# Probabilities times values in 64x64 tiles, one head and half sequence each

### Which function is being tuned?

```python
q, k, v = split(layernorm(x) @ W_qkv + b_qkv)
scores = einsum('bhnqd,bhnkd->bhnqk', q, k) * SCALE
attn = softmax(where(causal, scores, -inf))        # windows of 64
out = einsum('bhnqk,bhnkd->bhnqd', attn, v)        # this product is changed
x = x + out @ W_out + b_out
```

### Which lines change?

The value product is cut into tiles of 64 rows by 64 columns: one head, one window, 17 moving columns, the even heads of both sequences to one bank and the odd heads to the other. `v_rows` replaces `v_pairs` and has no zeros. The transposition of the next `hn` and what reads it move behind the values on TensorE, behind the copy of `x1nT` on ScalarE, and behind the normalisation (`att_out`) on VectorE.

```diff
-        v_pairs = sb("v_pairs", [P, TPC, NW, 2, PAIRS, VW])
+        v_rows = sb("v_rows", [P, TPC, NW, PAIRS, VW])
...
-            sp.wait_ge(pool_const, 2)
+            sp.wait_ge(pool_const, 1)
...
-            pool.memset(v_pairs[:, :, :, :, :, :], 0.0).then_inc(pool_const, 1)
...
                 probsT_out(i, 2)
                 probsT_out(i, 3)
-                if i + 2 < NC:
-                    hT_out(i + 2, u_bank[0])
                 if i == 0:
...
                     act.wait_ge(x1nT_ps, i)
                     copy_out(u_bank[1], x1nT_of(i - 1)[0], x1nT_hi)
+                if i + 2 < NC:
+                    hT_out(i + 2, u_bank[0])
                 lay_mask(i, 2)
                 lay_mask(i, 3)
...
-            def att_out(i, t, bank):
-                o = bank[:, 0:HEADS * VW].rearrange("p (h v) -> p h v", v=VW)
-                dve.reciprocal(rsum[:, t, :], o[:, :, DH]).then_inc(rsum_sb, 1)
-                dve.wait_ge(rsum_sb, TPC * i + t + 1)
-                dve.tensor_tensor(att[:, t, :].rearrange("p (h d) -> p h d", d=DH), o[:, :, 0:DH],
-                                  rsum[:, t, :].unsqueeze(2).broadcast_to([P, HEADS, DH]),
+            def att_out(i, h, bank):
+                o = bank[:, 0:TPC * PAIRS * VW].rearrange("p (a v) -> p a v", v=VW)
+                dve.reciprocal(rsum[:, h, :], o[:, :, DH]).then_inc(rsum_sb, 1)
+                dve.wait_ge(rsum_sb, 2 * i + h + 1)
+                dve.tensor_tensor(att[:, :, :].rearrange("p t (j h d) -> p (t j) h d", h=2, d=DH)[:, :, h, :],
+                                  o[:, :, 0:DH], rsum[:, h, :].unsqueeze(2).broadcast_to([P, TPC * PAIRS, DH]),
                                   ALU.mult).then_inc(att_sb, 1)
...
                 v_out(i + 1, g_bank[1])
-                if i + 2 < NC:
-                    hT_split(i + 2, u_bank[0])
                 if i > 0:
                     dve.wait_ge(x1nT_hi, i)
                     lo_of(u_bank[1], x1nT_of(i - 1), x1nT_lo)
-                for t in range(TPC):
-                    dve.wait_ge(pv_ps, TPC * i + t + 1)
-                    att_out(i, t, O_BANKS[t])
+                dve.wait_ge(pv_ps, i + 1)
+                for h in range(2):
+                    att_out(i, h, O_BANKS[h])
+                if i + 2 < NC:
+                    hT_split(i + 2, u_bank[0])
...
-            def values(i, t, bank):
-                for j in range(NU):
-                    for k in range(KT):
-                        pair = k * NU + j
-                        for w in range(NW):
-                            at = (t * KT + k) * P + WINDOW * w
-                            last = pe.matmul(
-                                bank[WINDOW * w:WINDOW * (w + 1), pair * 2 * VW:(pair + 1) * 2 * VW],
-                                probsT[j][:, at:at + WINDOW], v_pairs[:, t, w, :, pair, :],
-                                start=True, stop=True)
+            def values(banks):
+                for t in range(TPC):
+                    for j in range(NU):
+                        for k in range(KT):
+                            pair = k * NU + j
+                            col = (t * PAIRS + pair) * VW
+                            for w in range(NW):
+                                at = (t * KT + k) * P + WINDOW * w
+                                for h in range(2):
+                                    rows = slice(WINDOW * h, WINDOW * (h + 1))
+                                    last = pe.matmul(banks[h][WINDOW * w:WINDOW * (w + 1), col:col + VW],
+                                                     probsT[j][rows, at:at + WINDOW], v_rows[rows, t, w, pair, :],
+                                                     start=True, stop=True)
                 last.then_inc(pv_ps, 1)
...
             def attention_turn(bank, i=NC - 1):
+                pe.wait_ge(att_sb, 2 * (i + 1))
                 for t in range(TPC):
-                    pe.wait_ge(att_sb, TPC * i + t + 1)
...
-                if i + 2 < NC:
-                    pe.wait_ge(hn_sb, TPC * (i + 3))
-                    pe.wait_ge(pT_sb, NU * i + 1)
-                    turn(u_bank[0], hn, hT_ps)
                 if i > 0:
                     pe.wait_ge(pT_sb, NU * i + 2)
                     pe.wait_ge(x1n_sb, TPC * i)
                     turn(u_bank[1], x1n, x1nT_ps)
                 values_wait(i)
-                values(i, 0, O_BANKS[0])
                 pe.wait_ge(vt_sb, i + 2)
-                values(i, 1, O_BANKS[1])
+                values(O_BANKS)
+                if i + 2 < NC:
+                    pe.wait_ge(hn_sb, TPC * (i + 3))
+                    turn(u_bank[0], hn, hT_ps)
...
-            values(NC - 1, 0, u_bank[1])
             pe.wait_ge(x1_sb, 7)
-            values(NC - 1, 1, g_bank[1])
+            values((u_bank[1], g_bank[1]))
```

More of the change, by code:

```diff
@@ L264, in spread_values @@
                 if c > 0:
-                    sp.wait_ge(pv_ps, TPC * c)
+                    sp.wait_ge(pv_ps, c)
                 for w in range(NW):
                     for h in range(2):
-                        sp.dma_start(v_pairs[WINDOW * h:WINDOW * (h + 1), :, w, h, :, :],
+                        sp.dma_start(v_rows[WINDOW * h:WINDOW * (h + 1), :, w, :, :],
                                      v_tok[WINDOW * w:WINDOW * (w + 1), h, :, :, :]).then_inc(vh_dma, 16)
-            sp.wait_ge(pool_const, 2)
+            sp.wait_ge(pool_const, 1)
             spread_values(0)
@@ L978, in _ @@
             norm2(6)
-            dve.wait_ge(pv_ps, 15)
+            dve.wait_ge(pv_ps, 8)
             att_out(NC - 1, 0, u_bank[1])
-            dve.wait_ge(pv_ps, 16)
             att_out(NC - 1, 1, g_bank[1])
```

### Where does the old version spend its time?

One profiled execution on the slowest core, in us unless ns is written; L12 is line 12 of the kernel. 1 busy time (PEld: TensorE's weight loads), 2 busy tenths in 40 slices (PEclk: granted clock), 3 DMA queues, 4 the chain that ended last, 5 costly groups with the idle time before them and its releaser, 6 DMA issues.

```text
span 206.2 us, 5999 instructions
## 1 busy us (share of the span) xinstructions
PE 198.6 (96%) x2417; PEld 188.5 (91%) x2417; DVE 163.1 (79%) x410; ACT 133.8 (65%) x266; POOL 85.6 (42%) x173
## 2 busy tenths in 40 slices
PE   7799998999999999999999999999999999999993
PEld 5598788999999999999998999999989999999992
DVE  1799598779679797998794994644899999998684
ACT  3557847757857958679588564245898877565520
POOL 3495864091091081373010010104789466663400
PEclk9999999999999999999999999999999999999999
DMA  6976695111111112201211200000000011020113
GB/s 181 384 250 163 182 304 161 37 42 37 38 37 36 41 40 47 60 21 35 54 29 38 46 3 0 3 0 0 0 5 0 0 54 51 3 100 3 52 54 102
DMA packets 14204, 13.89 MB, mean 67 GB/s; under 512 B 1888, under 2 KB 12768, under 8 KB 14048
## 3 DMA queue, kind: packets, MB, share of 16 engines
q1 hardware_dynamic: 13888, 13.39, 22.7%
q10 hardware_dynamic: 288, 0.12, 0.4%
HBM read 7.34 MB, written 2.10 MB: 46 GB/s over the span
## 4 chain that ended last, share of the span: by engine, by line
PE 81%; DVE 10%; ACT 3%; DMA 2%; issue 1%; DVEq 0%; SPq 0%; ACTq 0%
PE g_bank L1214 15%; PE g_bank L1199 11%; PE u_bank L1199 8%; PE u_bank L1248 6%; PE u_bank L1185 6%; PE c_bank L1214 4%; PE c_bank L1296 4%; PE o_bank L1263 4%; PE g_bank L1263 4%; PE u_bank L1239 3%; PE g_bank L1283 2%; DVE probs L812 2%; DVE rowmax L810 2%; PE u_bank L1214 2%; DMA wqkv_raw<-in_w_qkv_dram 2%; PE u_bank L1314 2%
## 5 line engine op out<-in xcount | busy, mean ns | idle before, releaser
L303 POOL TENSOR_TENSOR ve<-mv,ln_eps 128x2 f32<-128x2 f32 x16 | 3.1, 197 | 78.3 <-DVE mv L787 78.3
L493 ACT ACTIVATE probs<-probs 128x512 f32<-128x512 f32 x32 | 20.2, 630 | 17.2 <-DVE probs L812 16.7
L812 DVE TENSOR_TENSOR probs<-u_bank,rowmax 128x512 f32<-128x512 f32 x32 | 22.1, 691 | 1.1
L810 DVE TENSOR_REDUCE rowmax<-u_bank 128x8 f32<-128x512 f32 x32 | 21.6, 676 | 0.9 <-PE u_bank L1239 0.9
L501 ACT ACTIVATE probsT<-u_bank 128x512 f32<-128x512 f32 x32 | 18.5, 596 | 4.7 <-PE u_bank L1248 4.7
L1248 PE MATMUL u_bank<-first_sb,probs 128*128 128x128 f32 x128 | 18.7, 275 | 1.2 <-ACT probs L493 1.2
L1248 PEld LDWEIGHTS u_bank<-first_sb,probs 128*128 128x128 f32 x128 | 14.4, 140 | 2.2 <-ACT probs L493 1.8
L784 DVE BATCH_NORM_STATS2 bn<-x_all 128x6 f32<-128x256 f32 x32 | 12.0, 416 | 4.7 <-DMA x_all<-in_x_dram 4.4
L497 ACT ACTIVATE u_bank<-mask_full 128x512 f32<-128x512 f32 x28 | 15.2, 614 | 0.0
L1199 PE MATMUL g_bank<-hT_hi,wqkv_hi 128*128 128x256 f32 x64 | 11.5, 302 | 0.4 <-ACT hT_hi L470 0.3
L305 POOL TENSOR_TENSOR rs<-ve,minus_half 128x2 f32<-128x2 f32 x16 | 11.2, 698 | 1.3
(11 more groups left out here) (292 smaller groups left out, 618.3 us busy)
## 6 DMA issues: line engine op xcount, KB each, us to landing
v_pairs<-v_tok SPq DMA_DIRECT2D x32, 68.0 KB, 2.3
v_all<-in_ctx_dram SPq DMA_DIRECT2D x1, 2048.0 KB, 11.9
k_two<-kT SPq DMA_DIRECT2D x56, 32.0 KB, 2.0
out_dram<-x_all SPq DMA_DIRECT2D x7, 256.0 KB, 2.2
x_all<-in_x_dram SPq DMA_DIRECT2D x1, 1280.0 KB, 9.9
w_raw<-in_weights_dram SPq DMA_DIRECT2D x1, 1032.0 KB, 5.6
x_all<-in_x_dram SPq DMA_DIRECT2D x3, 256.0 KB, 4.7
wqkv_raw<-in_w_qkv_dram SPq DMA_DIRECT2D x3, 256.0 KB, 4.0
```

Of the source, the lines that this page charges most:

```text
L493: act.activation(p[:, :, :, :], p[:, :, :, :], ACT.Exp, scale=ATT_SCALE).then_inc(exp_sb, 1)
L810: dve.tensor_reduce(rowmax[:, j, :], bank, AX_X, ALU.max).then_inc(max_sb, 1)
L812: dve.tensor_tensor(probs[j][:, :, :, :].rearrange("p u h k -> p (u h) k"), bank, rowmax[:, j, :].unsqueeze(2).broadcast_to([P, TPC * KT * ...
```

### How fast was the old version?

| | |
|---|---|
| median of 3 runs | 208.04 us (207.97 to 208.07) |
| the profiled execution's own time | 208.01 us |
| its span in the trace | 206.2 us |
| TensorE (PE) busy | 198.6 us, 96% |
| VectorE (DVE) busy | 163.1 us, 79% |
| ScalarE (ACT) busy | 133.8 us, 65% |
| GpSimd (POOL) busy | 85.6 us, 42% |
| share of PE on the chain that ended last | 81% |
| granted TensorE clock | full in every slice |

### Did it help?

Change in run time: +7.3%.

The changed kernel took 223.95 us in the median of 4 runs (221.79 to 225.69), the kernel before 208.06 (207.97 to 208.26): a ratio of 1.073, 95% interval 1.065 to 1.081, or 15.9 us more. The profiled execution took 225.69 us, the longest of the four, with a span of 223.9 us and a granted clock of 0.962; that of the others was 0.969 to 0.984.

The account below looks back on a forecast made before the run. The prediction took TensorE to bound the kernel from chunk 1 on. Chunk losses (1.75 us each in 3 to 5, 1.5 in 0, about 1 in 1 and 2, 0.4 in 6), less 0.2, gave about 9 us: 216.5 us, range 211.5 to 222.

Parts of the forecast that it names:

- main mechanism: Between values and next scores: hn's transposition, ScalarE's copy and four mask copies move behind the values, delaying the scores.
- the sum over the chunks: Whole kernel: losses of 1.5, about 1, about 1, three of 1.75, and 0.4; last gains 0.2; about 9 us.
- 3.4 us from the last value to the next scores: Values' end to next scores: 0.44 + 0.15 + 0.6 + 4 x 0.54 is 3.4 us, where it was 1.37.
- I take 1.8, a gain of 0.2 per chunk: Value matmuls on TensorE: 1.99 us becomes 1.8, between 2.3 at the scores' pace and perhaps 1.4 side by side.
- 0.4 us in chunk 6: Chunk 6, without the hn transposition: a loss of 0.4 us.
- 1.5 us for chunk 0 and about 1 each for 1 and 2: Early chunks: chunk 0 loses some 1.5 us; 1 and 2 about 1 each, 1.6 us of features covering most.
- 2.0 before it took off the gain of the tiles: Chunks 3 to 5: about 2.0 - 0.2 + the moved start, roughly 1.75 us lost per chunk.

### Why was the prediction wrong?

The prediction said slower, 216.5 us with a range of 211.5 to 222; 223.95 us was measured. Way and main mechanism were right, the size was not: 15.9 us were lost where 8.5 were forecast. The step that failed is the sum over the chunks. It put the lower clock at nothing (an estimate of 4.6 us here), counted a gain of 0.2 us a chunk from the tiles (measured: none, 2.06 us before and 2.05 after), and was too small for chunks 0 and 6. These are worked out below. (The terms add up to about 9, that is 217; the forecast took 8.5.)

**The main cause is the moved order.** The transposition of the next `hn` stands behind the values, and with it ScalarE's copy and the four mask copies that the next scores need. With that order alone, on the old tiles, the kernel took 219.11 us, 11.1 us more than before. The prediction summed 3.4 us from the last value to the next scores, from the durations of a transposition, a copy and four mask copies; 3.3 us was measured, where it had been 1.37: this step held. With three of the four mask copies put ahead of the late copy the changed kernel took 218.09 us, 5.9 us less.

**The gain from the tiles was mis-sized (step: "I take 1.8, a gain of 0.2 per chunk").** The values took 2.05 us, and 2.06 before: no gain, where 0.2 us a chunk was counted. The prediction took 1.8 us as a value between the scores' pace of 18 ns a record (2.3 us) and four tiles side by side (1.4 us). The tiles do run four side by side, but each has a price of its own. What is paid is 58 ns a record on each tile: 29 ns before with two 128x64 tiles side by side, 14.5 ns now with four 64x64 tiles, for twice the records. With twice the moving columns the values took 2.07 us, and with only two tiles side by side (all even heads first, then all odd ones; 230.18 us) 3.7 us. The Trainium skill says so in TensorEngine Tiling (Array Packing), Instruction Overhead: a matmul of one column takes as long as one of 60, and a tiling factor should not be taken from a dimension that is small already; the trace agrees, 58 ns with 17 and with 34 columns. What the 58 ns are, the runs did not separate. Two rows bear on it. The transpositions, with 128 stationary and 128 moving columns, went at 110 ns a record (four in 0.44 us). And behind the fall of the clock at 26.4 us four value records took 107 ns instead of 58, so the price grows when the clock halves. By the Trainium skill's TensorE: Matmul & The Clock Gate, LDWEIGHTS, the time of a weight load in ns is its columns divided by 1.2, whatever its rows: an estimate of 53 ns for 64 columns. That makes the weight load a candidate and no more: the trace's own weight-load records last 135 ns for 64 columns and 140 for 128, overlapping each other, and no run here varied the stationary columns alone.

**The price of a bank per parity was put inside the order.** The prediction saw that both normalisations now come after the last value, but gave them no sum of their own beyond 0.4 us in chunk 6. Alone the tiles with their banks cost: with the tiles in the old order the kernel took 214.21 us, 6.2 us more than before. In its profiled execution, at almost full clock, it was 4.7 us more, with 3.7 us of waits for the normalised output, where there had been 0.5. Where the order holds the scores anyway (chunks 2 to 4, 16.1 to 16.2 us with either tiles), that price is hidden; in chunk 6, which has no late `hn`, it is paid: 14.6 us with the tiles alone against 13.8 before, twice the 0.4 that the prediction gave this chunk. In the profiled execution of the change chunk 6 took 16.5 us, 2.6 more than before: the further 1.9 came with the lower clock, at which it ran from its start to 118.4 us, and with products of zeros in the gaps, at full clock, it took 14.8.

**The sums for chunks 0 and 1 were too small.** The forecast was 1.5 us for chunk 0 and about 1 each for 1 and 2; the order alone gave 2.1, 2.3 and 0.9. In chunk 0 the scores had followed the values by 1.2 us and now followed them by 3.3. Chunk 1 ran in part at the lower clock, where its scores took 2.0 us instead of 1.2. With products of zeros, at full clock, it was 2.3 us longer too, but 1.3 of that was a gap in its values, so that the forecast of 1 is near what is left. In chunks 3 to 5 it was 2.1 to 2.3, where the prediction had 2.0 before it took off the gain of the tiles.

**TensorE's clock was left out.** The prediction took it as full, as before. With the new idle time the granted clock had a median of 0.973 over four runs. In the profiled one TensorE was busy for 1.43 of the 2 us from 24 to 26 us, and from 26.4 us it ran at 1.2 GHz for about 10 us. A straight line through the four runs' times and clocks gives 1.7 us for each 0.01 and 219.3 us at a full clock: an estimate of 4.6 us for the clock, without which the time would lie within the range. With products of zeros in the gaps the profiled execution ran at full clock, and the median was 221.83 us. That is 2.1 us less, with the products' own price in it; the rest stays an estimate. The Trainium skill (TensorE: Matmul & The Clock Gate, HAM oscillation) says that idle waits between groups of matmuls bring the lower level; the waits of its case are far longer than any here. The trace agrees as to the order of events: this fall came behind such time, and the second, at 111.8 us, behind an idle gap of 1.33 us. But idle time is not all of it: with all even heads first (230.18 us) the clock fell after 92 us, behind 4 us in which TensorE was busy without a break. What brought that fall stays open.

**A gap that nothing in the profile explains was left out too**: 1.33 us in chunk 5 of the changed kernel's trace, and one of 0.4 to 1.5 us in or behind the values in the traces of four other kernels that issue a value record every 14.5 ns; none in the two with 6,000 instead of 7,000 instructions, and none in the one that has 7,000 but a record every 29 ns (all even heads first). That it is the supply of instructions in the fast stretch fits this. The traces also have packets of 16 KB in the queue that the profile calls "instruction", about one for every 250 of TensorE's records (matmuls and weight loads together), and each of the five gaps ended 1.2 to 1.6 us after one of them had landed. It is argued only; no run took the gap away.

Put together, at full clock by such lines through four runs each, all of it estimates: 208 before, +4.7 for the tiles alone, +9.9 for the order alone, +11.2 for both, since the first hides behind the second; and about 4.6 for the clock.

### What carries over to other kernels?

Before cutting a matmul into smaller tiles, multiply the time between its records by the number of tiles side by side, which gives what one tile pays: if the result does not follow the moving columns, half the columns and twice the tiles give nothing (here 2 x 29 ns and 4 x 14.5 ns, both 58). When an instruction moves behind another on one engine, follow its readers on the others and what stands behind them in program order: here work that was free beside the values became the wait of the next chunk. On a kernel whose TensorE is 96% busy, count new idle time twice, once as a wait and once as a possible fall of its clock.

### What did the hardware show that was not expected?

A 64x64 tile took 58 ns a record for 17 and for 34 moving columns of f32, the same as a 128x64 tile with 34, and 107 ns while the clock was at 1.2 GHz. Matmuls that follow each other on different halves of rows and columns went four abreast (14.5 ns a record), and on the same half of the rows two abreast (29 ns). With all even heads first and then all odd ones (230.18 us) TensorE was busy for 96% of the span and its granted clock was 0.955 all the same, lower than with any other order; no run shows why. Eleven products of zeros a chunk, some 0.12 us each, kept the clock at its full level in the profiled execution.
